# Transformer block on one core: first stage reordered, output transposes moved to the next phase

## The chip, the core and the metric

One core of a Trainium2 chip runs the whole program. The metric is the device time of one execution in microseconds. A core has five engines that run side by side and meet at semaphores: TensorE (PE in the rows; PEld is its weight loading), VectorE (DVE), ScalarE (ACT), GpSimd (POOL) and SyncE (SP), which here only issues DMAs. Each engine takes its instructions strictly in order.

## What is computed

```python
xn = _layernorm(x, axis=-1)                       # x: 4 x 1024 x 1024, fp32
qkv = xn @ W_qkv.T + b_qkv                        # 16 heads of 64
scores = jnp.einsum('bnqd,bnkd->bnqk', q, k) * scale   # causal mask, then softmax
out = jnp.einsum('bnqk,bnkd->bnqd', attn, v)
attn_out = out @ W_out.T + b_out
q1 = (xn * scale).astype(FP8); q2 = (input2 * scale1).astype(FP8)
ffn = jnp.einsum('bmk,kn->bmn', q1 / scale, q2 / scale1)
x = x + attn_out + ffn
```

## The kernel before

Every fp32 operand of a product is split into a high and a low half-precision part ("hi" and "lo"), and a product of two such operands is three matmuls per block of 128 (`split_product`, L786 to 791: 24 matmuls of 512 columns for a contraction of 1024). A split is made by transposing a 128x1024 tile on TensorE in two halves of four transposes (`transposed`, L766) into one of three `scores` banks; ScalarE writes the rounded hi part (`rounded`, L956), VectorE subtracts it for the lo part (`remainder`, L1064) and frees the bank. Weights are scaled by a power of two before they are split, and that power needs the largest value (W_v, biases) or the largest row norm (W_q, W_k, W_out) over all partitions.

The whole order of work is one list, `PROG` (L295), written out by `whole` (L284). Every engine runs through the same list and does its own part of each item (`for kind, *at in PROG`), so the list sets the order on every engine at once. An item that waits on an engine holds all that stands behind it on that engine.

`first_values` (L174) is the first stage: load the weights and the eight x tiles of batch 0, normalise and split x, find the maxima, split W_v, and form the 16 value products (`v`, a unit i of 0 to 15: eight row tiles by two halves of W_v, L825 and L1207). From unit 9 on each value product is followed by one projection unit (`proj`, four segments of six matmuls, L839) for the first two head pairs, and the tiles of W_q, W_k, W_out are split (`w`), stored to DRAM (`wst`) and their buffers loaded again (`ld2`). The second batch's x tiles are loaded (`xl`), normalised, split (`xf`) and stored (`xsw`) at the end of the stage. The items in short: `rv`, largest value of a W_v tile (L1095); `sq`, row sums of squares of a weight tile on ScalarE (L974); `xs`, row statistics on VectorE, the inverse root on GpSimd (`pow`, L1305) and the normalisation on VectorE (L1107 to 1113); `g1` and `g2`, a GpSimd reduction over partitions (L1308, L1311); `g1s` and `g2s`, a chain of small scalar operations on VectorE from which the scales come; `sv`, split of a W_v tile; `kb`, memsets of constant rows (L1222); `pe`, `ph`, `stk`, eviction of a projection on VectorE (L1233), its hi part on ScalarE and lo part on GpSimd (L1316), and four DMAs that stack the rows (L597).

Behind it come 32 phases, eight a batch, one for each pair of heads (`phase`, L95). A phase has 18 steps s. Each step forms the maxima of one score block for the next pair (`max`, L856, two `work` banks, reduced on VectorE at L1241), one score block of this pair (`st`, L882), its exponentials on ScalarE, the lo part on VectorE (`lo`, L1260), and, for s below 16, a projection segment for the pair after next. `mneg`, `mt` and `ml` turn the maxima into rows of the stacked operand (L1249, L881, L1255, and a DMA at L755); `pv` and `pvo` form and normalise the weighted values; `ot` (L928) transposes half of the pair's output into a `long` bank, from which ScalarE and `otl` (VectorE, L1280) write hi and lo. Projections, value products, outputs and `ot` share the two `long` banks, dealt out by `long_banks` (L308): an `ot` takes the bank not in use by a running projection, and otherwise the bank used last. Batches end with `outputs` (L249: `out` and `ffn` units) and, up to the third, `values` (L228) for the next one. In the last batch the `ffn` units are spread over phases 6 and 7, where no projections are left (L100 to 105); they need the quantised input (`xql`, L708) and weights (`w2q`).

The order around the change, in the kernel's own lines:

```python
        if s == 17:
            out += [("ot", g, 0), ("otl", g, 0)]
...
            out += [("xs", i + 3), ("xf", i + 3)]
```

## Time and profile before

| what | value |
|---|---|
| median of 3 runs | 2539.73 us (2537.08 to 2545.58) |
| the profiled execution's own time | 2542.48 us |
| its span, first to last instruction | 2540.7 us |
| busy: TensorE, VectorE, ScalarE, GpSimd | 2269.0, 1362.0, 1024.1, 636.8 us |
| mean granted TensorE clock | 0.962 of full speed |

The trace gives for each instruction its start, its duration and what released it. A row of a group has a line of the kernel, the engine, the operation, the tile written and the tiles read, the count, the busy time and the mean duration; idle time is that of the engine just before the instruction, with what ended it. The page's busy share of TensorE counts pipelined matmuls and is not a share of its peak.

### The profile page before, as it was taken

Reading aid. Unit: us, or ns where it says so; the run is one execution under the profiler, and the core shown is the slowest. Engines: PE = TensorE matmul, PEld = TensorE weight load, DVE = VectorE, ACT = ScalarE, POOL = GpSimd, SP = SyncE. Lnnn points to the kernel's source line nnn. Section 1 sums busy time; section 2 is a strip of 40 time slices with the busy share of each in tenths; the row PEclk is TensorE's granted clock in tenths of the full one; section 3 lists DMA queues with packets and bytes.
Section 4 is the critical chain, followed back from the end, with each engine's and each line's share of the span. In section 5 each row is a group of like instructions: output and inputs, shape, how many; then the busy total and the mean of one; then the engine's idle time right before and its main releaser. Section 6 shows DMA issues by size and latency. Waiting matters only on the chain.

```text
span 2540.7 us, 43206 instructions
## 1 busy us (share of the span) xinstructions
PE 2269.0 (89%) x17729; PEld 1244.0 (49%) x17729; DVE 1362.0 (54%) x2566; ACT 1024.1 (40%) x1689; POOL 636.8 (25%) x431
## 2 busy tenths in 40 slices
PE   3678569899999999999989999999999999999699
PEld 2344235555554455555554455555554445555354
DVE  5344457777742347666742347666752227776541
ACT  2433135565530026556630026656540026656430
POOL 0000016656312003434212003434212004434300
PEclk9798679999999999999999999999999999999899
DMA  8034432223434422223434321223434202221511
GB/s 331 13 150 163 142 126 83 80 87 118 130 97 169 148 84 53 64 74 97 125 94 173 142 91 53 63 75 96 125 93 174 100 1 64 67 66 47 185 48 52
DMA packets 132327, 263.14 MB, mean 104 GB/s; under 512 B 16908, under 2 KB 66084, under 8 KB 132132
## 3 DMA queue, kind: packets, MB, share of 16 engines
q1 hardware_dynamic: 132132, 260.38, 31.4%
q8 instruction: 141, 2.31, 0.4%
q14 instruction: 54, 0.44, 0.1%
HBM read 153.11 MB, written 56.62 MB: 83 GB/s over the span
## 4 chain that ended last, share of the span: by engine, by line
PE 79%; DVE 10%; issue 4%; ACT 3%; DMA 3%; SPq 1%; POOL 1%; ACTq 0%; DVEq 0%; POOLq 0%
PE long L789 49%; PE work L869 5%; PE scores L899 4%; PE scores L897 4%; PE work L822 3%; PE pv L923 3%; PE pv L921 3%; PE pv L925 3%; DVE max_parts L1241 2%; PE scores L772 2%; DVE p_region L1264 2%; DVE qk_rows L1233 1%; PE long L822 1%; PE work L873 1%; DMA stack_region<-in_L_attn_x_dram 1%
## 5 line engine op out<-in xcount | busy, mean ns | idle before, releaser
L789 PE MATMUL long<-xs_region,wqk_region 128*128 128x512 f16 x3072 | 748.1, 381 | 9.5 <-DVE ot_region L1280 7.1
L1241 DVE TENSOR_REDUCE max_parts<-work 128x1 f32<-128x512 f32 (+3 forms) x768 | 408.6, 554 | 373.2 <-PE work L869 248.6
L1047 ACT ACTIVATE p_region<-scores,scalars 128x512 f16<-128x512 f32 x576 | 394.6, 685 | 469.1 <-PE scores L902 299.5
L789 PEld LDWEIGHTS long<-xs_region,wqk_region 128*128 128x128 f16 x3072 | 290.5, 98 | 334.5 <-issue 9.9
L1316 POOL TENSOR_TENSOR qk_stage<-qk_rows,qk_stage 128x512 f16<-128x512 f32 x128 | 147.8, 1155 | 1113.0 <-ACT qk_stage L1015 1113.0
L1264 DVE TENSOR_TENSOR p_region<-scores,p_region 128x512 f16<-128x512 f32 x576 | 392.1, 681 | 3.7 <-ACT scores L1048 3.7
L1048 ACT ACTIVATE scores<-scores,scalars 128x512 f32<-128x512 f32 x576 | 376.7, 654 | 0.0
L1006 ACT ACTIVATE v_region<-long,scalars 128x512 f16<-128x512 f32 x64 | 44.0, 688 | 606.8 <-PE long L789 606.8
L921 PE MATMUL pv<-v_region,p_region 128*128 128x65 f16 x2304 | 225.8, 193 | 3.0 <-DVE o_rows L1273 3.0
L923 PE MATMUL pv<-v_region,p_region 128*128 128x64 f16 x2304 | 226.0, 195 | 0.0
L925 PE MATMUL pv<-v_region,p_region 128*128 128x65 f16 x2304 | 225.4, 192 | 0.0
L921 PEld LDWEIGHTS pv<-v_region,p_region 128*128 128x128 f16 x2304 | 213.7, 96 | 19.5 <-issue 3.5
L923 PEld LDWEIGHTS pv<-v_region,p_region 128*128 128x128 f16 x2304 | 213.2, 97 | 14.6 <-issue 0.3
L925 PEld LDWEIGHTS pv<-v_region,p_region 128*128 128x128 f16 x2304 | 213.4, 99 | 0.0
L869 PE MATMUL work<-stack_region 128*128 128x128 f16 (+1 forms) x528 | 163.9, 338 | 24.6 <-DVE max_parts L1241 24.3
L789 PE MATMUL long<-wo_region,ot_region 128*128 128x512 f16 x768 | 176.7, 390 | 10.1 <-DVE ot_region L1280 10.1
L897 PE MATMUL scores<-stack_region 128*128 128x512 f16 (+1 forms) x528 | 173.3, 328 | 11.1 <-DMA stack_region<-max_rows 11.1
L789 PE MATMUL long<-wo_region,xs_region 128*128 128x512 f16 x768 | 179.3, 396 | 0.0
L789 PE MATMUL long<-ot_region,xs_region 128*128 128x512 f16 x768 | 177.9, 393 | 0.0
L1212 DVE SCALAR_TENSOR_TENSOR v_region<-long,scalars,v_region 128x512 f16<-128x512 f32 x64 | 48.2, 753 | 231.8 <-ACT v_region L1006 231.7
L899 PE MATMUL scores<-stack_region 66*128 66x512 f16 (+1 forms) x528 | 170.3, 330 | 0.0
L789 PE MATMUL long<-v_region,ot_region 128*128 128x512 f16 x768 | 169.8, 379 | 0.0
(158 smaller groups left out, 2908.5 us busy)
## 6 DMA issues: line engine op xcount, KB each, us to landing
wqk_region<-w_split SPq DMA_DIRECT2D x60, 512.0 KB, 4.6
stack_region<-qk_stage SPq DMA_DIRECT2D x176, 128.0 KB, 2.4
wo_region<-w_split SPq DMA_DIRECT2D x7, 2048.0 KB, 8.2
ot_region<-in_L_attn_x_dram SPq DMA_DIRECT2D x24, 512.0 KB, 4.5
x_split<-ot_region SPq DMA_DIRECT2D x24, 512.0 KB, 2.9
xs_region<-x_split SPq DMA_DIRECT2D x6, 2048.0 KB, 9.0
stack_region<-qk_stage SPq DMA_DIRECT2D x176, 64.0 KB, 2.0
wo_region<-qk_stage SPq DMA_DIRECT2D x80, 128.0 KB, 2.4
```

Source lines behind the costliest of these rows:

```text
L789: ins = pe.matmul(bank[:, :], stationary(a, k), moving(b, k), start=(k == 0 and i == 0), stop=(k == n - 1 and i == 2))
L869: ins = pe.matmul(bank[:, off:off + w], QA[r][h][:, qt * T:(qt + 1) * T], KA[r][h][:, k:k + w], start=True, stop=True)
L897: pe.matmul(bank[:, off:off + w], KA[r][h][:, kb * T:(kb + 1) * T], QA[r][h][:, q0:q0 + w], start=True, stop=False)
L899: ins = pe.matmul(bank[:, off:off + w], KB[r][h][0:D + 2, kb * T:(kb + 1) * T], QB[r][h][0:D + 2, q0:q0 + w], start=False, stop=True)
L921: pe.matmul(PV[:, o:o + D + 1], P[:, pu, 0, q:q + T], V[:, kb, head, 0:D + 1], start=(kb == 0), stop=False, skip_group_check=True)
L923: pe.matmul(PV[:, o:o + D], P[:, pu, 0, q:q + T], V[:, kb, head, D + 1:2 * D + 1], start=False, stop=False, skip_group_check=True)
L925: ins = pe.matmul(PV[:, o:o + D + 1], P[:, pu, 1, q:q + T], V[:, kb, head, 0:D + 1], start=False, stop=(kb == qt), skip_group_check=True)
L1047: act.activation(P[:, u, 0, :], ST[n % 3][:, :], ACT.Exp, scale=s_("e_s"))
L1048: act.activation(ST[n % 3][:, :], ST[n % 3][:, :], ACT.Exp, scale=s_("e_s")).then_inc(st_exp, 1)
L1241: ins = v.tensor_reduce(m_part[:, h, qt, k // CH:k // CH + 1], WK[n % 2][:, off:off + w], AX.X, ALU.max)
L1264: v.tensor_tensor(P[:, u, 1, :], ST[n % 3][:, :], P[:, u, 0, :], ALU.subtract).then_inc(st_free, 1)
L1316: g.tensor_tensor(stage[:, n % 2, 1, :], qk32[:, :], stage[:, n % 2, 0, :], ALU.subtract).then_inc(pj_lo, 1)
```

## The change

The order of the first stage is new. x tiles 0 and 1 are loaded ahead of the W_v tiles. The item `xs` is parted: `xa` takes the statistics on VectorE, and `xn` does the inverse root and the whole normalisation on GpSimd, two tiles ahead of the product that uses them; the factor 1024 goes into the split. The maxima over partitions are formed without GpSimd: the column of maxima is transposed on TensorE (`gt`), reduced on VectorE and laid on a diagonal (`gd`), multiplied with ones on TensorE (`gb`) and copied (`gs`). They come three times, W_out's alone. Projections begin one unit earlier (behind unit 8), and the splits of weights, the maxima and the second batch's tiles are dealt out between the four segments of each projection. W_q and W_k tiles of the first pairs are loaded to where they are split; 16 weight tiles are loaded at the start, not 20 and four more. In the phases, `ot` of the first half goes from step 17 to step 2 of the next phase (except the last phase of a batch), `mt` and `ml` go one step later. In `out`, the wait for the last pair's transposes stands before that pair's three matmuls. In the last batch, the first half of `xql` is issued in phase 5, and the `ffn` units are at every second step from step 4. The diff, cut to its core:

```diff
-            s = 10 + 26 * n // OUT_UNITS
+            s = 4 + 2 * n
...
-        if s == 4 and p == 6 and b == B - 1:
-            out += [("xql", b, 0), ("xql", b, 1)] + [("yb", b, n) for n in range(OUT_UNITS)]
+        if s == 12 and p == 5 and b == B - 1:
+            out.append(("xql", b, 0))
+        if s == 2 and p == 6 and b == B - 1:
+            out += [("xql", b, 1)] + [("yb", b, n) for n in range(OUT_UNITS)]
...
-        if s == 1 and p > 0:
+        if s == 2 and p > 0:
             out.append(("mt", g, 1))
-        if s == NU + 1 and g + 1 < G:
+        if s == NU + 2 and g + 1 < G:
             out.append(("mt", g + 1, 0))
...
+        if s == 2 and p > 0:
+            out.append(("ot", g - 1, 0))
         if s == 3 and p > 0:
-            out.append(("pvo", g - 1, 1, 1))
+            out += [("otl", g - 1, 0), ("pvo", g - 1, 1, 1)]
...
-        if s == 17:
+        if s == 17 and p == PAIRS - 1:
             out += [("ot", g, 0), ("otl", g, 0)]
...
-    out = [("rv", i) for i in range(NT)] + [("xs", 0), ("g1",), ("xf", 0), ("sq", 0), ("sq", 1), ("xs", 1), ("g1s",),
-                                           ("xf", 1), ("sq", 2), ("sv", 0), ("sv", 1), ("xs", 2), ("sv", 2), ("sv", 3),
-                                           ("wvs", 0), ("xf", 2), ("sq", 3)]
-    sq = {0: (4, 7), 1: (7, 10), 2: (10, 13), 3: (13, 16), 4: (16, 20), 5: (20, 24)}
-    split = {7: (0, 2), 8: (2, 4), 9: (4, 7), 10: (7, 10), 11: (10, 13), 12: (13, 16), 13: (16, 18), 14: (18, 20),
-             15: (20, 22), 16: (22, 24)}
-    later = {12: (0, 1), 13: (1, 3), 14: (3, 5), 15: (5, 7), 16: (7, 8)}
+    out = [("xa", 0), ("xn", 0), ("xa", 1), ("xn", 1), ("rv", 0), ("rv", 1), ("xf", 0), ("rv", 2), ("rv", 3), ("xf", 1)]
+    out += [("rv", i) for i in range(4, NT)] + [("gm", 0), ("gt", 0), ("gd", 0), ("gb", 0), ("gs", 0)]
+    out += [("sv", i) for i in range(4)] + [("wvs", 0)]
+    sums = {0: (0, 2), 1: (2, 5), 2: (5, 8), 3: (8, 11), 4: (11, 14), 5: (14, 16), 13: (16, 20), 14: (20, 24)}
+    split = {7: (0, 2), 8: (2, 4), 9: (4, 7), 10: (7, 10), 11: (10, 13), 12: (13, 16), 15: (16, 19), 16: (19, 24)}
+    later = {11: (0, 1), 12: (1, 3), 13: (3, 5), 14: (5, 7), 15: (7, 8)}
...
+        small = []
+        if i + 2 < NT:
+            out += [("xa", i + 2), ("xn", i + 2)]
+            small.append([("xf", i + 2)])
...
-        if i < 5:
-            out += [("xs", i + 3), ("xf", i + 3)]
-        out += [("sq", j) for j in range(*sq.get(i, (0, 0)))]
-        if i == 4:
+        if 3 <= i < 7:
+            small.append([("sv", i + 1)] + [("wvs", 1), ("kb", 0), ("kb", 1)] * (i == 6))
+        small.append([("sq", j) for j in range(*sums.get(i, (0, 0)))])
         if i == 6:
-            out += [("sv", 6), ("sv", 7), ("wvs", 1), ("g2s",), ("kb", 0), ("kb", 1)]
-        if i >= 9:
-            g, n = divmod(i - 9, 4)
-            out += [("proj", g, n, s) for s in range(SEGS)] + proj_tail(g, n)
-        for j in range(*split.get(i, (0, 0))):
-            out += [("w", j), ("wst", j)]
-        if i == 8:
-            out += [("ld2", j) for j in range(12, 16)]
+            small.append([("gm", 1), ("gt", 1), ("gd", 1), ("gb", 1), ("gs", 1)])
+        if i == 15:
+            small.insert(0, [("gm", 2), ("gt", 2), ("gd", 2), ("gb", 2), ("gs", 2)])
+        if 13 <= i < 16:
+            small += [[("max", 0, j // NU, j % NU) for j in range(6 * (i - 13) + 2 * k, 6 * (i - 13) + 2 * k + 2)]
+                      for k in range(3)]
+        for n, j in enumerate(range(*split.get(i, (0, 0)))):
+            small.insert(2 * n + (i == 15), [("w", j), ("wst", j)])
         if i == 10:
-            out += [("xl", NT), ("xl", NT + 1)]
-        if i == 11:
-            out += [("ld2", j) for j in range(16, 20)] + [("xs", NT)]
-        if i == 13:
-            out += [("ld2", j) for j in range(20, 24)]
+            small.append([("xl", NT), ("xl", NT + 1), ("xa", NT), ("xn", NT)])
+        if i in (11, 12):
+            small.append([("ld2", j) for j in range(4 * i - 28, 4 * i - 24)])
         for k in range(*later.get(i, (0, 0))):
-            out += [("xf", NT + k), ("xsw", NT + k)]
-            if k + 2 < NT:
-                out.append(("xl", NT + k + 2))
-            if k + 1 < NT:
-                out.append(("xs", NT + k + 1))
-        if 13 <= i < 16:
-            out += [("max", 0, j // NU, j % NU) for j in range(6 * (i - 13), 6 * (i - 13) + 6)]
+            small.append([("xf", NT + k), ("xsw", NT + k)] + [("xl", NT + k + 2)] * (k + 2 < NT)
+                         + [("xa", NT + k + 1), ("xn", NT + k + 1)] * (k + 1 < NT))
...
+        if i >= NT and i < 2 * NT:
+            g, n = divmod(i - NT, 4)
+            for s in range(SEGS):
+                share = -(-len(small) // (SEGS + 1 - s))
+                for part in small[:share]:
+                    out += part
+                small = small[share:]
+                out.append(("proj", g, n, s))
+            out += proj_tail(g, n)
+        for part in small:
+            out += part
+        if i == 2 * NT:
             out += [("mneg", 0, 1), ("mt", 0, 1), ("ml", 0, 1), ("wl", 2), ("wl", 3), ("kb", 2)]
     return out
...
+            return [("w", 1), ("c", 1), ("b", 1), ("a", 1), ("b", 2), ("a", 2)][j // 4]
...
+            for k in range(2):
+                sp.dma_start(x_row(k), x_t[k, :, :]).then_inc(x0_dma[k], 16)
             for i in range(NT):
...
+                    sp.wait_ge(split_st[j // 4 - 2], 64)
...
-                        acc_formed(sp, ("proj", G - 1, 3))
-                        sp.wait_ge(q_sum, B * NT)
+
+                        acc_formed(sp, ("proj", G - 1, 1))
+                        sp.wait_ge(q_sum, b * NT + 4)
...
+                elif kind == "gt":
...
+                    bank = wrk_bank(("gt", i))
+                    pe.wait_ge(max_ready, i + 1)
+                    pe.transpose(bank[0:n, 0:T], s_(f"m{i}", n), ident[:, :]).then_inc(wrk_full, 1)
...
+                    pe.wait_ge(diag_ready, i + 1)
+                    pe.matmul(bank[:, 0:n], ones[0:n, :], diag[0:n, 0:n], start=True, stop=True).then_inc(wrk_full, 1)
...
                     elif n == NT:
                         pe.wait_ge(wo_dma[1], 16 * (b + 1))
-                    split_product(acc_bank(("out", b, n)), PAIRS, lambda l, k: OT[:, l, k, t * T:(t + 1) * T],
-                                  lambda l, k: WO[half][:, :, l, k, :]).then_inc(acc_full, 1)
+                    bank = acc_bank(("out", b, n))
+                    for lo, hi in ((0, PAIRS - 1), (PAIRS - 1, PAIRS)):
+                        if hi == PAIRS and n in (0, 4):
+
+                            freed(pe, ("ot", g, n // 4))
+                        ins = split_product(bank, PAIRS, lambda l, k: OT[:, l, k, t * T:(t + 1) * T],
+                                            lambda l, k: WO[half][:, :, l, k, :], lo, hi)
+                    ins.then_inc(acc_full, 1)
...
-                elif kind == "xs":
+                elif kind == "xa":
...
                         v.wait_ge(x_dma[k % 2], 16 * ((k - NT) // 2 + 1))
+                    if k >= 2:
+                        v.wait_ge(xn_ready, k - 1)
                     v.bn_stats(stats[:, 0:6], a[:, 0:CH])
                     me.step(v.bn_stats(stats[:, 6:12], a[:, CH:H]))
-                    me.step(v.bn_aggr(s_("mv", 2), stats))
-                    v.tensor_scalar(s_("var"), s_("mv", 2)[:, 1:2], 1e-5, None, ALU.add).then_inc(var_ready, 1)
-                    v.wait_ge(rstd_ready, k + 1)
-                    me.step(v.tensor_scalar(s_("rs10"), s_("rstd"), 2.0 ** 10, None, ALU.mult))
-                    v.tensor_scalar(a, a, s_("mv", 2)[:, 0:1], s_("rs10"), ALU.subtract, ALU.mult).then_inc(xn_ready, 1)
...
+                elif kind == "gd":
...
+                    wrk_formed(v, ("gt", i))
+                    me.step(v.tensor_reduce(s_("top")[0:n, :], WK[WRK["gt", i] % 2][0:n, 0:T], AX.X, ALU.max))
+                    v.sem_inc(wrk_free[WRK["gt", i] % 2], 1)
+                    v.tensor_scalar(diag[0:n, 0:n], ident[0:n, 0:n], s_("top")[0:n, :], None, ALU.mult).then_inc(diag_ready, 1)
...
+                    wrk_formed(v, key)
+                    me.step(v.tensor_copy(found[i], bank_of(key)[:, 0:len(G_COLS[i])]))
...
-                if kind == "xs":
+                if kind == "xn":
...
-                    g.tensor_tensor(s_("rstd"), s_("var"), s_("half"), ALU.pow).then_inc(rstd_ready, 1)
-                elif kind == "g1":
-                    g.wait_ge(max_ready, 1)
-                    g.partition_all_reduce(s_("g1", 2), s_("m1", 2), T, bass.bass_isa.ReduceOp.max).then_inc(gmax, 1)
-                elif kind == "g2":
-                    g.wait_ge(max_ready, 2)
-                    me.step(g.partition_all_reduce(s_("g2", 5), s_("m2", 5), T, bass.bass_isa.ReduceOp.max))
-                    g.tensor_tensor(s_("nrm", 3), s_("g2", 5)[:, 0:3], s_("root", 3), ALU.pow).then_inc(norm_ready, 1)
+                    me.step(g.tensor_tensor(s_("rstd"), s_(f"var{k % 2}"), s_("half"), ALU.pow))
+                    g.tensor_scalar(x_row(k), x_row(k), s_(f"mv{k % 2}", 2)[:, 0:1], s_("rstd"), ALU.subtract, ALU.mult)\
+                     .then_inc(xn_ready, 1)
```

## Rows read from the trace of the kernel before

**Rows 1.** The page: busy us, share of the span, instructions, by engine.

```profile
PE 2269.0 (89%) x17729; PEld 1244.0 (49%) x17729; DVE 1362.0 (54%) x2566; ACT 1024.1 (40%) x1689; POOL 636.8 (25%) x431
```

**Rows 2.** Busy us by stage; stretch, length, engines, then granted clock, DMA share, GB/s.

```profile
0.00:51.00 51.00, 11.77 (x58) 9.52 (x59) 27.65 (x52) 12.44 (x20) 3.73 (x16) 0.99 0.94 371
51.00:150.00 99.00, 66.52 (x270) 33.93 (x269) 35.40 (x80) 39.93 (x69) 4.03 (x7) 0.78 0.14 55
150.00:254.00 104.00, 84.83 (x418) 45.07 (x415) 43.88 (x66) 31.07 (x51) 6.86 (x7) 0.92 0.47 167
254.00:364.00 110.00, 61.73 (x270) 31.93 (x271) 53.05 (x101) 20.21 (x36) 6.69 (x9) 0.69 0.41 142
...
950.00:1316.00 366.00, 342.41 (x3342) 201.81 (x3341) 250.63 (x493) 217.42 (x359) 117.73 (x72) 1.00 0.27 77
```

**Rows 3.** What TensorE waited for up to 380 us: total, times, longest.

```profile
PE scores L772 <- DVE v_region L1113: 56.1, 7, 17.1
```

**Rows 4.** The same view from 380 us to the end.

```profile
PE long L934 <- DVE qk_rows L1233: 44.1, 30, 4.6
PE work L881 <- DVE max_negated L1249: 28.4, 23, 2.5
PE long L789 <- DVE ot_region L1280: 17.2, 10, 2.8
PE long L822 <- issue: 8.6, 1, 8.6
PE scores L897 <- DMA stack_region<-max_rows: 8.0, 1, 8.0
```

**Rows 5.** Timeline of the start: start, us, engine, line, operation, idle before it.

```profile
4.98 10.15 DVE L1098 TENSOR_REDUCE scalars<-stack_region 128x1 f32<-128x1024 f32 x8 [1.05 <-DMA stack_region<-in_L_attn_W_qkv_dram]
...
16.84 0.69 DVE L1107 BATCH_NORM_STATS2 scalars<-v_region 128x6 f32<-128x512 f32 x1 [1.72 <-DMA v_region<-in_L_attn_x_dram]
...
18.72 0.57 POOL L1305 TENSOR_TENSOR scalars<-scalars 128x1 f32<-128x1 f32 x1 [15.76 <-DVE scalars L1110]
...
26.96 0.37 POOL L1308 PARTITION_ALL_REDUCE scalars<-scalars  x1 [7.66 <-issue]
...
35.41 0.59 POOL L1305 TENSOR_TENSOR scalars<-scalars 128x1 f32<-128x1 f32 x1 [8.08 <-issue]
```

**Rows 6.** Groups of instructions, 0 to 364 us: busy, mean ns.

```profile
L789 PE MATMUL long<-wo_region,xs_region 128*128 128x512 f16 x192 | 53.5, 446 | 0.0
...
L1071 DVE SCALAR_TENSOR_TENSOR wo_region<-scores,scalars,wo_region 128x512 f16<-128x512 f32 x24 | 16.9, 746 | 10.0 <-ACT wo_region L959 10.0
...
L1113 DVE TENSOR_SCALAR v_region<-v_region,scalars 128x1024 f32<-128x1024 f32 x8 | 6.5, 812 | 0.3
```

**Rows 7.** The chain that ended last, first stage: start, us, what.

```profile
51.08 6.17 PE long L789 x24
...
166.19 10.37 PE long L789 x48
...
231.09 0.67 PE scores L772 x4
...
233.31 0.67 PE scores L772 x4
...
259.18 9.43 DMA ot_region<-in_L_attn_x_dram
...
359.01 4.62 DMA wqk_region<-w_split
363.68 2.74 PE long L789 x6
```

**Rows 8.** GpSimd's groups by form, whole span: busy, mean ns.

```profile
L1337 POOL TENSOR_TENSOR wo_region<-wo_region 128x1024 f32<-128x1024 f32 x32 | 75.1, 2348 | 0.0
...
L1343 POOL TENSOR_SCALAR wo_region<-wo_region 128x1024 f32<-128x1024 f32 x32 | 33.4, 1043 | 0.0
```

**Rows 9.** Timeline of VectorE's memsets, the first of four.

```profile
150.24 0.91 DVE L1222 MEMSET stack_region<- 2x1024 f16 x1 [0.27 <-PE scores L772]
```

242 lines of the change are left out of this document (123 added, 119 removed).

## The prediction

> **What bounds the kernel now.** I read the profile in this order: busy shares of the whole span, busy time by stage, what TensorE waited for, then the order of work at the start. TensorE is busy 89% of the span and no other engine passes 54% [rows 1], so time is to be had only where TensorE stands still or runs at its lower clock. The stages show where. In a middle block of eight attention phases (950 to 1316 us) it is busy 342.41 of 366 us at a granted clock of 1.00; in the first stage (0 to 364 us) it is busy 11.77 of 51, 66.52 of 99, 84.83 of 104 and 61.73 of 110 us, and the clock granted there is 0.78, 0.92 and 0.69 after the idle start [rows 2]. So the first stage holds some 139 us of standstill (364 less 224.9), and part of its busy time is matmuls at the lower of the two levels (1.2 of 2.4 GHz). Its largest wait is the transposes of the normalised input, which wait 56.1 us, seven times, for VectorE's normalisation at L1113 [rows 3]. Behind 380 us the waits are short and repeat: 44.1 us in 30 waits of the output transposes (L934) for the projection's eviction, 28.4 us in 23 of the maxima's transposes (L881), 17.2 us in 10 of long products for L1280, and one of 8.6 (L822) and one of 8.0 us (L897) in the last batch [rows 4].
>
> **Start to the first value product.** Today the eight W_v loads go first; their maxima start at 4.98 us, and x tile 0, the ninth load, is read at 16.84 [rows 5]: (16.84 - 4.98)/8 = 1.48 us a load. In the new order x0 and x1 lead, so the tenth load, the last W_v tile, is there at 4.98 + 9 x 1.48 = 18.3 us and reduced by 19.6 (10.15/8 = 1.27 us each). The maximum over partitions then goes through TensorE: a reduce, a clamp, a transpose, a reduce, a diagonal, a matmul, a copy, and the same seven small scalar steps as today. No row has this chain. Its nearest rows are the GpSimd reduction that it replaces: 7.66 us of idle before it, 8.08 us after it [rows 5]; from below, a chain of some 14 small VectorE and TensorE steps of 0.15 to 0.3 us. I take 3.7 us (bounds 2 and 8), as all its steps are small ones. The Trainium skill (GPSIMD Reference, section 4.1) sends a reduction over partitions to GpSimd; by that rule this step gains nothing and the sum is 12 us smaller (7.66 + 0.37 + 8.08 less 3.7). The idle around that one instruction speaks against the rule here. At 23.3 us W_v is split: four tiles, eight halves, VectorE 0.746 us a half [rows 6], with the filling of the pipe 8 us. So the first value product starts near 31 us, against 51.08 [rows 7]: 20 us gained.
>
> **Value products 0 to 6.** Now a unit costs 24 matmuls plus the row's normalisation, which VectorE only begins behind the unit before. In the new order statistics (VectorE) and normalisation (GpSimd) run two rows ahead; behind each product only eight transposes follow. Twenty-four matmuls at full clock cost 10.37/2 = 5.19 us, four transposes 0.67 us [rows 7]. Seven products, six rows and four W_v tiles: 7 x 5.19 + 10 x 1.34 = 49.7, plus 1 us of slow start: the seventh ends at 82 us. The normalisation on GpSimd has no row either; bounds are its one-input operation of the same size (1.043 us) and its two-input one (2.348 us) [rows 8]. I take 1.05 us, as the operation reads one tile and two columns. Up to row 7 a whole unit covers either price. The Trainium skill (GPSIMD Reference, section 8) calls VectorE about twice as fast at elementwise work; from 0.812 us on VectorE [rows 6] that is an estimated 1.6 us, and the sum would grow by some 2 us in all, at the three uncovered rows below.
>
> **The second maximum.** Behind product 6 TensorE has a transpose that waits for VectorE, and product 7 is queued behind it. VectorE has first the eviction, W_v tile 7, and four memsets of the stack rows (0.91 us each and a short wait [rows 9]), over 4 us; with the small chain that is 8 us after product 6, 1.3 of them under transposes. Then product 7 (5.2), and three halves of W tiles before product 8: 3 us. Product 8 starts at 82 + 6.7 + 5.2 + 3 = 97, and I add 4 us for lower clock: 101.
>
> **Products 8 to 15 with projections.** TensorE's own work: eight times 10.37 (48 matmuls [rows 7]), 17 W tiles and eight x tiles at 1.34, 18 maxima units at about 0.4 (an estimate: 10.37/48 = 0.22 a matmul, and a mask): 83 + 33.5 + 7 = 123.5 us. Now the splitting runs bare, at 2.22 us a tile (231.09 to 233.31 [rows 7]); in the new order it lies between projection segments of 1.3 us, and I cost 17 tiles at their transposes alone, with ScalarE and VectorE (1.5 us a tile) under the matmuls. If that cover fails, it is 0.9 us a tile, 15 us. Stalls remain. x tile 8 is loaded behind four stack DMAs at the end of unit 10, and VectorE's statistics wait for it with the evictions queued behind: 5.2. Three times two x tiles stand one segment apart, and the second waits for statistics, the power and the normalisation: 3 x 4.5. The load of tile 11 stands behind four W_out loads that wait for the stores of W tiles; such a load took 9.43 us [rows 7]: 3. The third maximum: 3. Together 25 us, and 10 us for matmuls at the lower clock behind them, as today (L789 takes 446 ns a matmul in the mean of one group [rows 6]). 101 + 123.5 + 25 + 10 = 259.
>
> **The end of the stage.** Five W tiles are left without matmuls: 5 x 2.22 = 11, and 1 for the maxima's rows. Then, as today, the maxima's DMA and the weight load for the third pair stand in line on SP; the load alone takes 4.62 us, up to the projection at 363.68 [rows 7], and I count 9 for both. 259 + 12 + 9 = 280, against 363.68: **the first stage gives 84 us**, bounds 60 and 110.
>
> **The phases.** The output transposes of the first half (`ot`, 0) go from step 17 to step 2 of the next phase. At 17 they take the bank of the projection just formed and wait for its eviction, in VectorE's backlog; at step 2 they take the other one, long free. Of the 30 waits some 26 move and four (phase 7 of each batch) stay: 44.1 x 26/30 = 38 us. The maxima's transposes (`mt`) go one step of 2 us later, and VectorE loses an operation of 0.75 us ahead of them: I count 24 of 28.4. Against this, the bank of the moved transposes is now wanted by the second projection unit at step 4, with L1280 at step 3 before it; and steps 16 and 17 give TensorE 0.75 us each where VectorE needs some 2, so part of the backlog shows elsewhere. I take back 13 us. In `out`, TensorE waits for the transposes only before the last of eight pairs: 21 matmuls (4.5 us) cover waits of 2 to 3 us, four times, 6 of the 17.2 us [rows 4]. Sum 38 + 24 - 13 + 6 = 55, bounds 20 and 75. In the values of later batches the same GpSimd step has a product of 5.19 us as cover: nothing, up to 3 us a batch at the two-input price.
>
> **The last batch.** Half of the quantised input is fetched a phase earlier, so the 8.6 us wait goes, and feed-forward units fill steps 4 to 9, where scores wait 8.0 us for the maxima's DMA [rows 4]. But that DMA now stands behind the second fetch as well, and the units need the second weights, issued as phase 6 begins. I count 10 (0 to 15).
>
> **Sum.** 84 + 55 + 10 = 149. The profiled execution is 2542.5 us (span 2540.7), 2.8 over the median of 2539.7: 2393.5 there, 2391 by the median.
>
> **Rivals.** (a) The second half of the first stage keeps the rows' chain bare: for all eight x tiles statistics (1.88 us, 16.84 to 18.72 [rows 5]), power and a normalisation at 2.35 us stand in TensorE's path, 8 x 4.8 = 38 instead of 13.5, and 5 more at low clock. For it: one slot before each row, and SP's queue. Against: projection segments lie between. 30 us less gain: 2421. (b) VectorE's backlog in the phases only shows at another wait, so that of 55 us 10 are left: 2436. For it: VectorE does 250 us in 366, and TensorE's steps 16 and 17 are short; against: it has 115 us free in the same block [rows 2]. (c) More than forecast: stalls overlap, 110 + 70 + 15: 2345. (d) Slower than before: at step 4 the second projection unit waits for L1280, with `st` and `max` queued behind. With first stage and last batch at 94 and no phase gain, 28 phases must lose 94/28 = 3.4 us each before the time is above today's; at 4 us it is 2558. VectorE's lag seen today is 1.5 us a wait (44.1/30), so it is unlikely. (e) The moves cancel inside the first stage, because loads set its pace (against it: DMA is busy 0.94 in the first 51 us, but 0.14 to 0.47 later [rows 2]), and the rest gives under 0.3%: 2540.
>
> **How the numbers follow.** Forecast 0.55 (its own range 2365 to 2415), (a) 0.20, (b) 0.10, (c) 0.10, (d) 0.03, (e) 0.02. The range 2345 to 2440 takes in the forecast, (a), (b) and the nearer half of (c), and leaves out (d), (e) and the tails. About 0.3% is what a measurement here can tell from no change. Faster 0.95, within it 0.02, slower 0.03.
>
> **What would show it.** First value product near 31 us; no wait for a normalisation at L772 before product 7; about 7 us of standstill before product 7; projection of the third pair near 280 us; first-stage clock above 0.9; L934 and L881 waits under 25 us together; GpSimd's normalisation at 1.05 us. I am wrong if product 8 starts behind 115 us (small chains dearer), if the stage ends behind 300 us (loads, rows), or if new waits for L1280 pass 1 us a phase.

## The result, and the profile after

The changed kernel takes 2482.51 us (median; 2476.87 to 2482.92) against 2541.87 us for the kernel before on the same chip: a ratio of 0.976 (95% interval 0.974 to 0.979). It gains 59 us where 149 were forecast, so the time lies some 42 us above the range. The profiled execution has a span of 2481.1 us, against 2540.7.

The engines of the whole span on the page after answer [rows 1]: TensorE is busy 9 us less, but GpSimd 123 us more.

```profile
PE 2260.3 (91%) x17738; PEld 1243.6 (50%) x17738; DVE 1331.7 (54%) x2514; ACT 1028.4 (41%) x1689; POOL 759.7 (31%) x463
```

The stages answer [rows 2]: stretch, length, then busy us of TensorE, its weight loads, VectorE, ScalarE and GpSimd, then granted clock, DMA share and GB/s. After:

```profile
0.00:34.81 34.81, 11.51 (x52) 9.20 (x52) 23.23 (x45) 8.72 (x13) 10.49 (x17) 1.00 0.91 364
34.81:296.18 261.37, 194.26 (x968) 106.69 (x968) 121.86 (x233) 95.38 (x160) 71.31 (x38) 0.88 0.41 146
296.18:669.40 373.22, 349.48 (x3318) 202.76 (x3319) 272.61 (x503) 222.09 (x361) 182.70 (x103) 0.96 0.32 93
669.40:791.90 122.50, 115.41 (x598) 53.74 (x597) 26.78 (x40) 2.84 (x6) 21.20 (x17) 0.97 0.42 143
791.90:917.80 125.90, 97.95 (x450) 47.21 (x448) 35.25 (x65) 19.32 (x31) 34.79 (x16) 0.92 0.29 102
917.80:1256.40 338.60, 335.14 (x3326) 199.71 (x3325) 247.32 (x490) 215.98 (x356) 116.81 (x71) 1.00 0.28 81
```

The same stages before, from the first phase on (the first stage ends at 363.7 there):

```profile
363.70:740.90 377.20, 346.11 (x3319) 203.17 (x3320) 273.22 (x505) 223.52 (x364) 183.15 (x104) 0.97 0.31 91
740.90:857.90 117.00, 116.07 (x595) 53.54 (x596) 25.11 (x37) 0.95 (x2) 20.02 (x16) 0.98 0.43 150
857.90:951.00 93.10, 90.24 (x449) 44.63 (x448) 42.06 (x81) 18.43 (x31) 4.38 (x8) 1.00 0.38 138
951.00:1312.10 361.10, 337.51 (x3327) 199.92 (x3326) 250.23 (x492) 217.42 (x359) 117.73 (x72) 1.00 0.27 76
```

Taken over all four batches, these stretches give the whole account:

| stage | before, us | after, us | change | forecast |
|---|---|---|---|---|
| first stage | 363.7 | 296.2 | -67.5 | -84 |
| phases, batch 0 | 377.2 | 373.2 | -4.0 | |
| phases, batches 1, 2, 3 | 361.0, 361.0, 366.6 | 338.6, 338.6, 344.0 | -67.4 | |
| all phases, last batch's end among them | | | -71.4 | -59 |
| outputs, batches 0, 1, 2 | 117.0, 119.8, 117.0 | 122.5, 122.4, 122.5 | +13.6 | -6 |
| values for batches 1, 2, 3 | 93.1, 92.1, 83.0 | 125.9, 125.0, 83.0 | +65.7 | 0 |
| sum | | | -59.6 | -149 |

The first stage and the phases together gave 138.9 us where 143 were forecast, but by two misses that cancel: 16.5 short and 12.4 over. The rest was lost in two stages that the forecast had at almost nothing: the values of batches 1 and 2, and the outputs. Part of the outputs' 13.6 us is only the boundary between two rows of the table: the first output product, with which the outputs begin here, now starts 1.4 us behind the last mask of the attention and not 4.3. Counted from that mask, the outputs of batches 0 to 2 became 4.9 us longer (366.7 to 371.6) and the phases up to it 60.6 us shorter, by 1.0, 19.5, 19.5 and 20.5 in the four batches.

TensorE's waits up to 320 us (engine, tile, line, releaser: total, times, longest) answer [rows 3]. The wait for a normalisation is still there, now for GpSimd's at L1335:

```profile
PE scores L770 <- POOL v_region L1335: 23.6, 8, 8.1
PE scores L770 <- POOL ot_region L1335: 19.4, 3, 6.5
PE work L880 <- DVE scalars L1135: 15.1, 3, 6.9
```

From 330 us on, they answer [rows 4]. The waits on the projection's eviction and on the maxima are nearly gone; GpSimd's normalisation, the load of the first input tile in the values for batches 1 and 2 (named "issue" here) and the last transposes of the outputs have come:

```profile
PE scores L770 <- POOL ot_region L1335: 34.2, 14, 2.6
PE scores L770 <- issue: 20.7, 2, 10.7
PE work L945 <- DVE o_rows L1301: 20.3, 3, 7.1
PE work L866 <- DVE max_parts L1269: 15.9, 11, 3.6
...
PE long L787 <- DVE ot_region L1308: 6.9, 6, 2.5
...
PE long L945 <- DVE qk_rows L1261: 2.8, 3, 0.9
```

The timeline of one row in the values for batch 1 (start, us, engine, line, operation, idle before it) shows how the wait comes about:

```profile
814.77 5.88 PE L787 MATMUL long<-wo_region,xs_region 128*128 128x512 f16 x24
...
816.25 0.68 DVE L1119 BATCH_NORM_STATS2 scalars<-ot_region 128x6 f32<-128x512 f32 x1
...
818.73 3.79 POOL L1335 TENSOR_SCALAR ot_region<-ot_region,scalars 128x1024 f32<-128x1024 f32 x1
...
822.57 1.92 PE L770 MATMUL scores<-ident,ot_region 128*128 128x128 f32 x8 [1.92 <-POOL ot_region L1335]
```

The normalisation takes 3.79 us, not 1.05. And the tile that is normalised beside a product is transposed right behind that same product: the statistics wait for the split of the tile before (816.25), so statistics, power, normalisation, transposes and split make one closed chain of 822.57 - 813.04 = 9.53 us a row (the row before began its transposes at 813.04), beside one product of 5.2 us.

One product beside a row is what the kernel before had as well, as its values for batch 1 show:

```profile
877.38 5.34 PE L789 MATMUL long<-wo_region,xs_region 128*128 128x512 f16 x24
...
879.03 0.68 DVE L1107 BATCH_NORM_STATS2 scalars<-ot_region 128x6 f32<-128x512 f32 x1
...
881.60 0.81 DVE L1113 TENSOR_SCALAR ot_region<-ot_region,scalars 128x1024 f32<-128x1024 f32 x1
...
882.56 1.04 PE L772 MATMUL scores<-ident,ot_region 128*128 128x128 f32 x8
```

From the statistics to the end of the normalisation it took 3.4 us there (879.03 to 882.41) and takes 6.3 now (816.25 to 822.52). The change has also reordered `values`, which the section on it does not name: statistics and normalisation of a tile stand ahead of product i and its transposes behind product i, where they stood behind products i and i + 1. For most rows that leaves one product beside the row's work. But the first tile's transposes now come one product sooner after its load is issued, and TensorE waits 10.7 us for it in batch 1, 2.9 before.

### The profile page after: what moved, and what is told of

It is laid out like the page before. It is cut to its first block, busy times and chain, and to the rows that moved or that the text cites. A ratio compares the mean times of both kernels' runs of the same rounds, so it can differ in the third digit from the quotient of the medians.

```text
span 2481.1 us, 43218 instructions
## 1 busy us (share of the span) xinstructions
PE 2260.3 (91%) x17738; PEld 1243.6 (50%) x17738; DVE 1331.7 (54%) x2514; ACT 1028.4 (41%) x1689; POOL 759.7 (31%) x463
## 4 chain that ended last, share of the span: by engine, by line
PE 77%; DVE 8%; POOL 6%; issue 3%; DMA 3%; ACT 2%; SPq 1%; DVEq 0%; ACTq 0%; POOLq 0%
PE long L787 46%; PE work L866 5%; PE scores L908 4%; PE scores L910 4%; PE work L819 3%; PE pv L934 3%; POOL ot_region L1335 3%; PE pv L932 3%; PE pv L936 2%; PE scores L770 2%; DVE max_parts L1269 1%; POOL v_region L1335 1%; PE work L870 1%; PE scores L913 1%; PE long L945 1%
## 5 line engine op out<-in xcount | busy, mean ns | idle before, releaser
L787 PE MATMUL long<-xs_region,wqk_region 128*128 128x512 f16 x3072 | 755.6, 382 | 8.6 <-DVE ot_region L1308 6.9
L787 PEld LDWEIGHTS long<-xs_region,wqk_region 128*128 128x128 f16 x3072 | 291.4, 98 | 331.7 <-issue 19.6
L934 PE MATMUL pv<-v_region,p_region 128*128 128x64 f16 x2304 | 225.9, 195 | 0.0
L934 PEld LDWEIGHTS pv<-v_region,p_region 128*128 128x128 f16 x2304 | 213.1, 97 | 13.5 <-issue 0.3
L787 PE MATMUL long<-wo_region,xs_region 128*128 128x512 f16 x768 | 177.8, 393 | 1.6 <-DVE wo_region L1080 1.6
L787 PE MATMUL long<-ot_region,xs_region 128*128 128x512 f16 x768 | 176.2, 390 | 0.0
L866 PE MATMUL work<-stack_region 128*128 128x128 f16 (+1 forms) x528 | 159.6, 330 | 17.8 <-DVE max_parts L1269 13.1
L787 PE MATMUL long<-wo_region,ot_region 128*128 128x512 f16 x768 | 174.5, 386 | 0.0
L787 PE MATMUL long<-v_region,ot_region 128*128 128x512 f16 x768 | 169.8, 379 | 0.0
```

The source lines that it names most:

```text
L787: ins = pe.matmul(bank[:, :], stationary(a, k), moving(b, k), start=(k == 0 and i == 0), stop=(k == n - 1 and i == 2))
L866: ins = pe.matmul(bank[:, off:off + w], QA[r][h][:, qt * T:(qt + 1) * T], KA[r][h][:, k:k + w], start=True, stop=True)
L934: pe.matmul(PV[:, o:o + D], P[:, pu, 0, q:q + T], V[:, kb, head, D + 1:2 * D + 1], start=False, stop=False, skip_group_check=True)
```

## The experiments

All are edits of the changed kernel; times are medians, and the kernel before took 2541 to 2542 us beside each.

**The values stages: order or price?** Two edits and both together. In e1 the transposes of a tile come one product later, at the place that they had in the kernel before; as the statistics stay ahead, a row then has two products beside it. In e2 VectorE normalises and GpSimd keeps only the power; e3 is both.

```diff
-        if i in at:
-            k = at[i]
+        if i - 1 in at:
+            k = at[i - 1]
             out += [("xf", k), ("xsw", k)]
```

```diff
+                elif kind == "xn":
+                    k, = at
+                    v.wait_ge(rstd_ready, k + 1)
+                    v.tensor_scalar(x_row(k), x_row(k), s_(f"mv{k % 2}", 2)[:, 0:1], s_("rstd"), ALU.subtract, ALU.mult)
...
-                    g.tensor_scalar(x_row(k), x_row(k), s_(f"mv{k % 2}", 2)[:, 0:1], s_("rstd"), ALU.subtract, ALU.mult)
```

> The changed kernel, but in the values stages of batches 1 and 2 a tile's split follows one product later, as in the kernel before; GpSimd still normalises. Theory 'order' (the split now stands behind the very product beside which the tile is loaded and normalised): each of the two stages falls from 125.5 to about 94 us, total 2482 - 63 = 2419. Rival 'price' (GpSimd's 3.79 us for a tile costs wherever it stands): the stages stay above 115 us, total above 2460.

> The changed kernel and its order, but VectorE normalises again (one operation, GpSimd only forms the inverse root). Theory 'price': the row chain of the first stage falls from 8.8 to about 6.4 us and TensorE's work covers it; first stage 296 to about 270, the two values stages 125.5 to about 104 (the wait for the first tile's load stays), total 2482 - 26 - 43 = 2413. Rival 'order': the chain stays serial, first stage above 290, values above 118, total above 2460.

> Both edits: VectorE normalises, and in the values stages the split follows one product later. If price and order are the two causes: first stage about 270, values 93 each, phases as in the changed kernel: 2482 - 26 - 65 = 2391, which was the forecast for the change. If something else holds the values stages, they stay above 100 us and the total above 2405.

Measured: 2424.27, 2408.89 and 2395.13 us (ratios to before 0.954, 0.947, 0.942, each within 0.003). Outputs and values for batch 1 together (from the last mask of batch 0's attention to the first of batch 1's), in the order before, after, e1, e2, e3:

```profile
736.58:951.10 214.52, 207.07 (x1048) 98.70 (x1049) 70.19 (x123) 22.19 (x38) 25.56 (x25) 0.98 0.40 142
```

```profile
668.04:917.86 249.82, 213.85 (x1049) 101.47 (x1050) 63.39 (x107) 23.09 (x38) 55.99 (x33) 0.95 0.35 122
```

```profile
668.43:889.00 220.57, 207.24 (x1048) 99.84 (x1049) 62.43 (x107) 22.18 (x38) 55.93 (x33) 0.98 0.39 138
```

```profile
648.60:873.37 224.77, 208.96 (x1049) 100.21 (x1049) 68.99 (x115) 22.12 (x38) 25.62 (x25) 0.96 0.38 136
```

```profile
647.38:862.42 215.04, 206.52 (x1049) 99.13 (x1050) 68.75 (x115) 22.10 (x38) 25.61 (x25) 0.98 0.40 142
```

Two products cover even the dear normalisation (e1, 29 us back). With the cheap one, one product covers every row but the first (e2, 25 us back): what is left is above all the first tile, for which TensorE waits 7.8 us in e2, 2.9 before and 1.6 in e3. With both edits the stretch is as long as before. So, with one product beside a row as before, the price makes some 25 of the 35 us and the first tile's earlier place some 10. Not run was GpSimd's normalisation in the very order of the kernel before, with one product beside a row. The projection with which the phases begin starts in e2 at 276.81 us instead of 296.18 (in e3 at 276.02), as one product doesn't cover the normalisation there either: 19 to 20 us of its price lie in that stage.

```profile
276.81 2.74 PE L787 MATMUL long<-xs_region,wqk_region 128*128 128x512 f16 x6 [1.54 <-DMA wqk_region<-w_split]
```


**What makes GpSimd's normalisation dear.** e4 adds a bench behind the last product, where VectorE is idle: forms of GpSimd operations on a 128x1024 tile.

> The changed kernel with a row of GpSimd operations on a 128x1024 fp32 tile behind the last product, with VectorE idle: two constants; one column; column and constant; two columns (the form of the change); two columns at half the width; two columns as multiply and add; and two broadcast columns as tensor-tensor operations. Theory 'price': two constants 1.04 us, two columns 3.79, half the width about 1.95, one column between 1.04 and 3.79. Rival 'contention' (VectorE beside it stretched the operation): two columns fall to 1.05 to 2.4 us here.

Measured (GpSimd's timeline; L1402 two constants, L1405 two columns, both subtraction then multiplication; L1403 multiplication by one column; L1406 is L1405 at half the width; L1407 multiplication then addition of two columns):

```profile
2475.37 3.63 POOL L1402 TENSOR_SCALAR p_region<-p_region 128x1024 f32<-128x1024 f32 x1
2479.10 2.85 POOL L1403 TENSOR_SCALAR p_region<-p_region,scalars 128x1024 f32<-128x1024 f32 x1
...
2485.87 3.78 POOL L1405 TENSOR_SCALAR p_region<-p_region,scalars 128x1024 f32<-128x1024 f32 x1
2489.75 2.07 POOL L1406 TENSOR_SCALAR p_region<-p_region,scalars 128x512 f32<-128x512 f32 x1
2491.92 1.20 POOL L1407 TENSOR_SCALAR p_region<-p_region,scalars 128x1024 f32<-128x1024 f32 x1
```

The starts are as far apart as the durations say, so the spans can be trusted here. Work of VectorE beside it is ruled out as the cause: it stood idle and the pair still took 3.78. The columns are not the cause either (two constants took 3.63; 1.04 had been expected for them). What is left is the pair of operations: subtraction and multiplication cost 3.8 us, multiplication and addition 1.20, and the row of [rows 8] from which 1.05 was taken, L1343, is a multiplication and a multiplication. e10 uses that: the same normalisation as a multiplication and an addition.

```diff
-                    g.tensor_scalar(x_row(k), x_row(k), s_(f"mv{k % 2}", 2)[:, 0:1], s_("rstd"), ALU.subtract, ALU.mult)
+                    me.step(g.tensor_scalar(s_("shift"), s_(f"mv{k % 2}", 2)[:, 0:1], s_("rstd"), -1.0, ALU.mult, ALU.mult))
+                    g.tensor_scalar(x_row(k), x_row(k), s_("rstd"), s_("shift"), ALU.mult, ALU.add)
```

> The changed kernel in its own order, GpSimd still normalises, but by x * rstd + (-mean * rstd), a multiplication and an addition of two columns, with one more small operation for the second column, in place of a subtraction and a multiplication. Behind the last product of the bench of forms the pair cost 1.20 us against 3.78. Theory (the price sits in the pair of operations): the normalisation takes 1.1 to 1.4 us in the stages too and the small operation some 0.5, so 2.1 us of the 3.0 that VectorE saved by taking it over come back at each row: 2482 - 73 x 2.1/3.0 = 2431 (2420 to 2445). Rival (the price in the stages is the hand-over between engines or other work on the chip, not the form): the operation stays above 2.5 us and the total above 2465.

Measured: 2417.37 us (ratio 0.952, 0.951 to 0.953), a little better than the theory's interval; the small operation costs 0.26 us and not 0.5, which may be why. GpSimd's groups up to 300 us (count, busy, mean ns):

```profile
L1336 POOL TENSOR_SCALAR ot_region<-ot_region,scalars 128x1024 f32<-128x1024 f32 x8 | 9.6, 1199 | 0.8
...
L1335 POOL TENSOR_SCALAR scalars<-scalars 128x1 f32<-128x1 f32 x16 | 4.2, 262 | 1.7
```

The first stage ends at 277.4 us. With the price near the one that the forecast took (1.20 and 0.26 against 1.05), its end is within 3 us of the forecast 280.

**The phases: which move carries the gain?** e5 puts the output transposes of half 0 back to step 17, e6 the maxima's transposes back to one step earlier.

```diff
-        if s == 2 and p > 0:
-            out.append(("ot", g - 1, 0))
...
-        if s == 17 and p == PAIRS - 1:
+        if s == 17:
```

```diff
-        if s == 2 and p > 0:
+        if s == 1 and p > 0:
             out.append(("mt", g, 1))
-        if s == NU + 2 and g + 1 < G:
+        if s == NU + 1 and g + 1 < G:
             out.append(("mt", g + 1, 0))
```

> The changed kernel with one part undone: the output transposes of half 0 go back from step 2 of the next phase to step 17 of their own. In the traces the phases of batches 1 and 2 went from 361.0 to 338.6 us each. Theory (the two moves share this as the prediction sized them, 38 to 24): 22.4 x 38/62 = 14 us a batch come back, phases of batches 1 and 2 at about 352 us, waits of the output transposes for the projection's eviction return at about 1 us a phase and more, total near 2482 + 3 x 14 = 2524 (2510 to 2535). Rival (the later maxima transposes carry the gain, and the output transposes' waits were VectorE's backlog showing at one place rather than another): phases stay within 3 us of 338.6, total 2475 to 2492.

> The changed kernel with the other part undone: the maxima's transposes (and what follows them) go back one step earlier, the output transposes stay where the change put them. Theory (shares 38 to 24): 22.4 x 24/62 = 9 us a batch come back, phases of batches 1 and 2 at about 347 us, waits for the maxima of VectorE return at about 1 us each, total near 2482 + 3 x 9 = 2509 (2497 to 2520). Rival (the maxima waited only because the output transposes stood ahead of them, so that with those gone the step costs nothing): phases within 3 us of 338.6, total 2475 to 2492.

Measured: 2507.67 (ratio 0.986, 0.984 to 0.988) and 2513.81 us (0.989, 0.987 to 0.991). The attention of batch 1, first to last mask, in the order after, e5, e6:

```profile
917.86:1255.03 337.17, 334.64 (x3322) 199.18 (x3320) 245.95 (x488) 215.04 (x355) 116.81 (x71) 1.00 0.28 81
```

```profile
917.67:1262.70 345.03, 335.43 (x3322) 198.79 (x3320) 246.46 (x488) 215.14 (x355) 116.78 (x71) 1.00 0.28 80
```

```profile
915.24:1267.77 352.53, 337.94 (x3322) 199.88 (x3320) 246.65 (x488) 214.85 (x355) 116.59 (x71) 1.00 0.27 78
```

TensorE's waits in that stretch that came back, in e5 and then in e6:

```profile
PE long L943 <- DVE qk_rows L1259: 8.7, 7, 2.0
```

```profile
PE work L892 <- DVE max_negated L1277: 9.9, 7, 1.4
```

Both moves count, so both rivals fall, but the shares are the other way round: undoing the output transposes costs 7.9 us a batch (14 expected), undoing the maxima's 15.4 (9 expected), where 9.9 us of waits come with 3.3 us more of TensorE's busy time and short waits. Over all batches they cost 25 and 31 us, against 38 and 24 in the forecast; e6's total lies in its theory's interval, e5's between those of its theory and its rival. The kernel before takes 356.70 us for the same stretch, 19.5 more than the changed one. Counted from there, e5 is 11.7 us shorter and e6 4.2, so some 3.7 us come only with both moves.

**Batch 0.** Its phases gave 4 us where batches 1 and 2 gave 22.4 each. GpSimd quantises the second feed-forward weights there. e8 leaves out 960 of the 1024 columns of that work (the first two of four operations in the diff; the others likewise).

```diff
-                    me.step(g.tensor_tensor(w2y, w2y, w2m, ALU.add))
-                    me.step(g.tensor_tensor(w2y, w2y, w2m, ALU.subtract))
+                    me.step(g.tensor_tensor(w2y[:, 0:64], w2y[:, 0:64], w2m[:, 0:64], ALU.add))
+                    me.step(g.tensor_tensor(w2y[:, 0:64], w2y[:, 0:64], w2m[:, 0:64], ALU.subtract))
...
```

> The changed kernel, but GpSimd's part of quantising the second feed-forward weights works on 64 of their 1024 columns, so that these weights are not the reference's and the output is not either; all waits and the order stay. In batch 0 these operations run beside the attention phases, which took 377.2 us before and 373.2 after, where batches 1 to 3 lost 22.4 each. Theory (GpSimd's pace, and with it VectorE's slower operations beside it, holds batch 0): phases of batch 0 at 345 to 355 us, total 2482 - 23 = 2459 (2450 to 2465). Rival (batch 0 is held by the weights' own chain of loads, ScalarE and VectorE steps): phases of batch 0 at 368 to 374, total 2475 to 2485.

Measured: 2450.76 us (ratio 0.964, 0.962 to 0.966), nearly all of it in batch 0: from its first projection to its last mask it takes 343.1 us instead of 371.8. The trace after shows one way in which this work reaches TensorE (timeline of one tile):

```profile
382.34 2.36 POOL L1381 TENSOR_TENSOR ot_region<-ot_region 128x1024 f32<-128x1024 f32 x1
...
383.71 1.54 DVE L1073 TENSOR_SCALAR wo_region<-wo_region 128x1024 uint32<-128x1024 uint32 x1
384.78 2.67 POOL L1382 TENSOR_TENSOR ot_region<-ot_region 128x1024 f32<-128x1024 f32 x1
385.28 2.71 DVE L1074 TENSOR_SCALAR wo_region<-wo_region 128x1024 f32<-128x1024 f32 x1
```

VectorE's two operations end at 385.25 and 387.99, each 0.54 or 0.55 us behind the GpSimd operation that had begun before it (384.70, 387.45). So do all 13 of these 16 operations that take longer than 0.8 us in batch 0; without a GpSimd operation beside them they take 0.69. By the Trainium skill (SBUF — State Buffer, Who interferes with whom) VectorE in a two-port mode and GpSimd share a pair of ports under an exclusive lock, and the one that comes second waits until the first is done; these rows agree in that VectorE ends behind GpSimd. e12 puts GpSimd's two operations behind its rounding of the input tile; e14 puts SyncE's store of that tile two steps later as well, behind the load of the next weights.

```diff
-            put(s, ("qs", b, t), *[("wr", t)] * (b == 0))
+            put(s, ("qs", b, t))
...
-            put(s, ("qr", b, t), *[("wd", t)] * (b == 0))
+            put(s, ("qr", b, t), *[("wr", t)] * (b == 0))
...
+            put(s, *[("wd", t)] * (b == 0), ("qd", b, t))
```

```diff
-            put(s + 2, ("qw", b, t))
             if b == 0:
                 put(s + 3, ("ww", t), *[("w2l", t + 1)] * (t + 1 < NT))
+            put(s + (4 if b == 0 else 2), ("qw", b, t))
```

> The changed kernel, with the same work on the same engines, but GpSimd's first two operations on a tile of the second feed-forward weights come behind its rounding of the input tile (one step of four later, the rest of that tile's chain behind them), so that they no longer run while VectorE rounds the input tile in batch 0. In the changed kernel those two operations of VectorE took 1.50 and 1.96 us there against 0.69 elsewhere, each ending about 0.55 us after the GpSimd operation beside it. Theory (VectorE stands until GpSimd's operation is done, and TensorE behind VectorE): both operations back to 0.69 to 0.8, phases of batch 0 from 373 to 345 to 352, total 2482 - 24 = 2458 (2452 to 2466). Rival (GpSimd's amount of work holds batch 0, so its order changes nothing): phases 366 us and more, total 2474 to 2490.

> The kernel with GpSimd's weights' operations apart from VectorE's rounding, and SyncE's store of each quantised input tile in batch 0 put two steps later, behind the store and the load of the weights. In the kernel before this edit VectorE's two operations were back at 0.69 us, but phases of batch 0 fell only from 371.8 to about 362.4 us, where leaving out most of GpSimd's arithmetic on the weights gives 343.2. SyncE waited there 28.7 us in 8 for GpSimd at that store, and ScalarE 11.0 us in 7 for the load of the next weights' tile behind it. Theory (the late load holds ScalarE, and with it the softmax): ScalarE's wait falls to 2 us or less, phases of batch 0 at 346 to 354, total 2473 - 12 = 2461 (2453 to 2467). Rival (GpSimd's amount of work itself holds the stacks of q and k, which pass through it): ScalarE's wait falls too, but phases stay at 358 to 364, total 2468 to 2478.

Measured: 2473.16 (ratio 0.973, 0.971 to 0.975) and 2459.49 us (0.967, 0.965 to 0.970). Batch 0's phases in e12 and in e14:

```profile
296.03:658.56 362.53, 345.60 (x3314) 202.13 (x3314) 255.17 (x501) 221.07 (x360) 181.28 (x103) 0.97 0.32 95
```

```profile
295.83:646.66 350.83, 341.25 (x3314) 201.00 (x3314) 254.59 (x501) 221.07 (x360) 181.13 (x103) 0.98 0.33 98
```

SyncE's waits in batch 0 at the store of the weights in the changed kernel and at the store of the input tile in e12, and ScalarE's wait for the weights' tile in e12, which e14 does not have:

```profile
SPq L666 <- POOL wo_region L1388: 32.8, 7, 5.6
```

```profile
SPq L667 <- POOL wo_region L1374: 28.7, 8, 4.3
```

```profile
ACT ot_region L1033 <- DMA ot_region<-in_L_ffn_input_dram: 11.0, 7, 2.8
```

In e12 VectorE's operations are back at 0.69 us, and 9 us come, less than its theory gave and more than its rival: SyncE now stood 28.7 us at the store of the input tile, the weights' load was queued behind it, and ScalarE waited for that load. In the changed kernel the same load stood behind the store of the weights, which waited 32.8 us. In e14 SyncE's two waits are down to 1.4 and 1.7 us, ScalarE's is gone and the phases take 350.8 us, with GpSimd as busy as ever (181 us). So of the 28.7 us of e8, 21.0 (371.8 - 350.8) come back by order alone, with the lock and the queue taken away and no work left out; the last 7.7 were not taken apart.

**The outputs.** In `out`, product 0 now starts before the last transposes, but VectorE's eviction of it waits for GpSimd's bias row, which waits for late x rows; the last pair's `pvo` stands behind it on VectorE, and the transposes behind that. These waits of the transposes are 20.3 us in 3 now and were 5.4 in 3 before:

```profile
686.33 4.93 POOL L1396 TENSOR_TENSOR stack_region<-stack_region 128x512 f32<-128x512 f32 x4 [15.55 <-DMA stack_region<-in_L_attn_x_dram]
687.69 0.75 DVE L1233 SCALAR_TENSOR_TENSOR stack_region<-long,scalars,stack_region 128x512 f32<-128x512 f32 x1 [14.95 <-POOL stack_region L1396]
...
689.56 1.11 PE L945 MATMUL work<-ident,o_rows 128*128 128x128 f32 x4 [7.09 <-DVE o_rows L1301]
```

e7 puts that eviction behind `pvo`; e9 does the same on top of e3.

```diff
-            out += [("pvo", g, 1, 1), ("wo1", b)]
+            out += [("pvo", g, 1, 1), ("oute", b, 0), ("wo1", b)]
...
-                elif kind == "out":
+                elif kind == "out" and at[1] > 0 or kind == "oute":
```

> The changed kernel, but VectorE evicts output product 0 of each batch after the last pv of the phase instead of before it. In the trace of the changed kernel VectorE stands 15 us before that eviction, for GpSimd's y + bias, which waits for late x rows, and TensorE's second half of output transposes waits 7.1 us behind it, three times (20.3 us). Theory (a queue behind the eviction): the 7.1 us waits fall to 2 or less, outputs of batches 0 and 2 go from 122.5 to about 117, total 2482 - 15 = 2467 (2462 to 2473). Rival (the accumulator bank that the eviction frees, or the same late rows, is wanted next anyway): the wait moves to the next output product and outputs stay within 2 us, total 2478 to 2488.

> Three edits together on the changed kernel: VectorE normalises, the transposes of an input tile follow one product later in the values stages, and the eviction of output product 0 stands behind the last pv. The first two alone gave 2395.1 us, the third alone 2472.2 against 2482.5 for the changed kernel. Theory (the third acts at another place than the first two): 2395 - 10 = 2385 (2378 to 2390). Rival (it only moves a wait that the later rows take back): 2392 to 2398.

Measured: 2472.18 us (ratio 0.972, 0.970 to 0.975) and 2390.78 us (0.941, 0.939 to 0.944). In e7 the 7.1 us waits are gone, but most of each comes back at a later product for the same late rows:

```profile
PE long L787 <- DVE stack_region L1233: 10.7, 2, 5.8
...
PE long L787 <- DVE wo_region L1233: 4.6, 1, 4.6
```

That is 15.3 of the 20.3 us. The queue was one cause, the late load the other. e7's total lies in its theory's interval, but its outputs take 121.1, 121.7 and 121.2 us, within 2 of the changed kernel's, as its rival said; its profile is shorter by 5.2 us before the first outputs and by 10.8 in the values of batches 1 and 2 as well (granted clock 0.94 there, 0.92 in the changed kernel), where the edit changes nothing. The total moved by 10 in e7 and by 4 in e9, whose interval overlaps that of e3; what of this the edit gave is open.

**All edits together.** e13 is e9 with the edit of e12, e15 with that of e14.

> All four edits together: VectorE normalises, input transposes one product later, the eviction behind the last pv, the weights' operations of GpSimd apart from VectorE's rounding. Theory (they act in four different places): 2385 - 24 = 2361 (2352 to 2370). Rival (the order of GpSimd's work gives nothing): 2380 to 2390.

> The best kernel so far (2381.9 us: VectorE normalises, input transposes one product later, eviction behind the last pv, weights' operations apart), with the same later store in batch 0. Theory: 2382 - 12 = 2370 (2362 to 2376). Rival: 2378 to 2388.

Measured: 2381.86 us (ratio 0.938, 0.936 to 0.940), in the rival's interval by the number but not for its reason: the order of GpSimd's work gave 8.9 us here as well (2390.78 - 2381.86), though less than the 24 that were counted, as in e12; and 2369.21 us (0.932, 0.929 to 0.934), faster than both kernels and 113 us below the changed one.

## Why the prediction was wrong, point by point

- **Values of later batches: the step that failed, 66 of the missing 89 us.** It said that the same GpSimd step has a product of 5.19 us as cover and costs nothing. The product was there, as in the kernel before, but the step takes 3.79 us instead of 1.05, so that the row's chain is longer than its cover: that is some 25 of 35 us a batch (e2; e10, at 1.20 us, has 1.9 us of these waits left). The other 10 are the first tile, whose transposes the change put one product nearer to its load; the forecast had no term for that. The bound that it named for itself, 3 us a batch, was a tenth of the loss.
- **GpSimd's price.** "I take 1.05 us, as the operation reads one tile" chose the row by its number of inputs; its operations were others. The upper bound, 2.348 us, was a two-input row, so the true 3.79 lay outside both ends. By the Trainium skill (GPSIMD Engine Reference, section 4.1) a one-input operation is roughly line-rate on GpSimd; here VectorE took 0.81 us and GpSimd 3.79, so the measurement decides against that rule for this pair.
- **The first stage, 67.5 of 84 us, inside its bounds.** The start came near: the first value product at 34.81 us (31 forecast; 33.43 in e2 and 32.47 in e10, so that part of the delay is GpSimd's price too), the small chain for the maxima took 27.65 - 23.78 = 3.9 us (3.7 forecast), the waits before product 7 were 6.9 and 0.8 us (7 forecast). Wrong was "two rows ahead": statistics, normalisation and transposes of a tile lie in one unit, with one product beside them, and the chain of 8.8 us a row paces TensorE (its transposes start at 40.98, 49.80 and 58.63). So product 7 starts at 107.02 us, where the forecast's sum has 82 + 6.7 = 88.7, and product 8 at 118.15, past the sign at 115 us, though not for the reason given with it, dearer small chains. From product 7 to the end of the stage it is 189.2 us against 191.3 in the sum. That is rival (a)'s chain, at a higher price and in the first half of the stage, not the second: with the price near the forecast's, e2, e3 and e10 end the stage at 276 to 277 us, the forecast at 280. The clock stayed at 0.88, not over 0.9, behind these waits.
- **The phases and the last batch, 71.4 us against 59.** Up to the last mask it is 60.6 us, and that this comes so near to 59 is luck: batch 0 gave almost nothing, the others more than their share. The waits at L934 and L881 fell from 72.5 us [rows 4] to 2.8 from 330 us on, so the backlog of rival (b) did not come back at another place in batches 1 to 3. The shares were the wrong way round (e5, e6). The last batch's own 10 us were not tested by a run; its two waits of 8.6 and 8.0 us [rows 4] are 5.3 and 5.2 now. In batch 0 rival (b) did happen, with a cause that the prediction did not look for: TensorE's waits there were 25.4 us at L934, L881 and L789 and are 21.5 at L866 and L787, as GpSimd and the queue on SyncE held VectorE and ScalarE (e8, e12, e14).
- **`out`, -6 forecast, +13.6 measured, +4.9 from the last mask on.** The product does start early, but the step did not name what is queued behind the eviction on VectorE: `pvo`, and with it the very transposes that the split was to cover (e7).
- **Rival (d)** did not appear: the waits for the moved transposes' low part (L1308) are 6.9 us in all after 330 us.

## What to carry to other kernels

Price a new operation from a row with the same operation pair, not only the same engine, size and number of inputs, and where there is none, give it no upper bound from another kind. A step that is made by a shared function is used in every stage that calls it: for each of them count what lies between its start and its user. Before a wait is called covered, name what stands behind it on its engine's queue; here an eviction, a store and a rounding each held work that had nothing to do with them.

## What the runs showed of the hardware

- GpSimd's time for one 128x1024 fp32 tile depends on the pair of operations: 1.20 us for multiplication and addition of two columns, 1.05 for two multiplications by constants (L1385 after, 1047 ns), 2.85 for a single multiplication by a column, 3.8 for subtraction and multiplication. From 512 to 1024 columns the last goes from 2.07 to 3.78.
- VectorE's operations from SBUF to SBUF on such a tile took 0.69 us, and up to 2.73 when a GpSimd operation was under way at their start; in batch 0 of the changed kernel all 13 slowed ones ended 0.55 us behind it. Its reductions from PSUM kept 553 ns on average in batch 0 and in batch 1.
- A maximum over partitions by TensorE and small VectorE steps took 3.9 us, with the scales formed from it, where the GpSimd reduction of 0.37 us stood between 7.66 and 8.08 us of GpSimd's idle time [rows 5].
